# Linear attention on one core: the numerator head by head on 64-row halves, and Q one feature tile a step

## The chip, the cores and the metric

The kernel runs on one core of a Trainium2 chip. Its time is the device time of one execution in microseconds (us). The names of the engines: TensorE multiplies matrices (PE in the profile, PEld for its weight loads), VectorE is DVE, ScalarE is ACT, GpSimd is POOL, SyncE issues the DMAs (SP). A matmul's *stationary* operand is loaded into the 128x128 array as weights, and its *moving* operand streams through; the result goes to PSUM, which has banks of 512 float32 values per partition.

## The reference

A decoder layer in three parts: linear attention, cross attention with rotary positions, and a feed-forward with 4-bit weights. Only the first is touched. It works on x of 16 batches x 128 tokens x 512 features, with 32 heads of 64:

```
h = layernorm(x)                                   # per token, 512 features
q = relu(h @ Wq), k = relu(h @ Wk), v = h @ Wv     # 32 heads of 64
kv      = sum over tokens of k (x) v               # 64 x 64 per batch and head
key_sum = sum over tokens of k                     # 64 per batch and head
out = (q @ kv) / clip(q . key_sum, 1e-6)           # per token and head
x = x + out @ Wo + bo
```

## The kernel before

The attention handles the 32 heads in 8 groups of 4 heads (256 features, two *pairs* of heads, or two feature tiles of 128) and, inside a group, the 16 batches. One (group, batch) is a *step*: 8 x 16 = 128 steps. The code unrolls two groups (STEPS = 32) and repeats that four times: once as `steps(0, True)`, with the layer norm worked in, and three times in a loop. Float32 accuracy of the projections comes from splitting operands into a high and a low part and adding three products (`matmul_split`, lines 50 to 52); the products of K with V, the numerator and the transposes are single float32 matmuls.

TensorE runs a software pipeline. In its iteration s it does, in this order: every fourth iteration, the products of Q for four batches (two feature tiles, each 4 x 3 products of 512 columns, into the two banks of `q_ps`); the K and V projection of step s (12 products, line 349, into one of two banks of `kv_ps`); the kvm group of step s-1 (line 359: per head V^T-with-ones by K, four matmuls of 65 columns, each on 64 *columns* of the array, odd heads on the upper half, into one bank); the numerator of step s-2 (line 369: two matmuls, one for each pair of heads); two transposes of the scaled output rows of step s-3 (line 382); and the output projection of step s-4 (6 products). The 65th column of a head carries the denominator, since V has a column of ones.

A numerator matmul multiplies a pair's 128 features of Q (stationary, 128 tokens wide) by `kv_diag`, a block diagonal of the pair's two 64x65 blocks with zeros beside them: 130 columns, of which each head uses its own 65. The zeros are set once by GpSimd, and VectorE copies the two blocks (line 440, two copies of 64 partitions, one per diagonal place).

VectorE's iteration s: the copies of kvm of step s-1; for step s-2 the clip of the denominator, the reciprocal and the scaling (lines 446, 449, 452); the low part of the transposed output of step s-3 (line 457); the addition into x for step s-4 (line 464). ScalarE copies Q (both tiles every fourth iteration, with relu, line 294), K (relu) and V, and the high part of the transposed output. Every hand-over has a semaphore of its own, and the order on each engine is the order of the code. In the first four iterations of the first pass, layer norm of the next four batches stands between the steps: ScalarE normalises them after it has copied K and V (`ln.scalar`), TensorE transposes, ScalarE takes the high part and VectorE the low.

Of the kernel before, what the change touches and what calls it, by code (L numbers as in the profile page):

```python
# [16 lines left out]
F32 = mybir.dt.float32  # L17
# [5 lines left out]
ALU = mybir.AluOpType  # L23
ACT = mybir.ActivationFunctionType
AX_X = mybir.AxisListType.X

P = 128
# [5 lines left out]
def done(n):  # L33

    return START + 1 + n
# [103 lines left out]
def linear_attention(nc, x, stats, ident, ones, minus_half, x_dram, Wq, Wk, Wv, Wo, bo):  # L143
# [6 lines left out]
    KT = D // P  # L150
    NB = x.shape[1]
    HD = 64
# [3 lines left out]
    AUG = HD + 1  # L156
    with ExitStack() as ctx:
# [15 lines left out]
        kv_diag = [sb(f"kv_diag{i}", [P, PAIRS, 2 * AUG], F32) for i in range(2)]  # L173
        denom = [sb(f"denom{i}", [P, HG, 1], F32) for i in range(2)]
        inv = [sb(f"inv{i}", [P, HG, 1], F32) for i in range(2)]
# [4 lines left out]
        q_ps = ps("q_ps", [P, 2, 512], F32)  # L180
        kv_ps = ps("kv_ps", [P, 2, 512], F32)
        kvm_ps = ps("kvm_ps", [P, 512], F32)
        num_ps = ps("num_ps", [P, 512], F32)
# [3 lines left out]
        ln_ps = [t[:, :, :].rearrange("p h (k t) -> p h k t", k=KT) for t in (q_ps, last_ps, last_ps, last_ps)]  # L187
        num_heads = num_ps[:, 0:HG * AUG].rearrange("p (h e) -> p h e", h=HG)
# [7 lines left out]
        ones_set, zeros_set = sem("ones_set"), sem("zeros_set")  # L196
# [45 lines left out]
        def _(pool):  # L242
# [3 lines left out]
            for i in range(2):  # L246

                pool.memset(kv_diag[i][:, :, :], 0.0).then_inc(zeros_set, 1)
# [25 lines left out]
        def _(act):  # L274
# [11 lines left out]
            def steps(it, first):  # L286
                n0 = it * STEPS
                for s in range(STEPS + 3):
                    if s % 4 == 0 and s < STEPS:
                        blk = it * (STEPS // 4) + s // 4  # L290
                        act.wait_ge(num_done, done(blk * 4 - 5))
                        for f in range(PAIRS):
                            act.wait_ge(q_done, done(blk * 2 + f))
                            act.activation(q_cols[s // 4 % 2][:, f, :], q_ps[:, f, :], ACT.Relu)\  # L294
                                .then_inc(q_copied, 1)
# [26 lines left out]
        def _(pe):  # L322
# [3 lines left out]
            def steps(it, first):  # L326
                n0 = it * STEPS
                for s in range(STEPS + 4):
# [4 lines left out]
                    if s % 4 == 0 and s < STEPS:  # L333

                        w, blk, tok = wq[s // NB], it * (STEPS // 4) + s // 4, s % NB * P
                        pe.wait_ge(q_copied, done(blk * 2 - 1))
                        for f in range(PAIRS):
                            for k in range(KT):
                                mm = matmul_split(pe, q_ps[:, f, :], [w[i][:, k, f * P:(f + 1) * P] for i in range(2)],
                                                  [h_cols[i][:, k, tok:tok + 4 * P] for i in range(2)], k == 0, k == KT - 1)  # L340
                            mm.then_inc(q_done, 1)
# [20 lines left out]
                    if 2 <= s < STEPS + 2:  # L362

                        n, p, sl = n0 + s - 2, (s - 2) % 2, s - 2
                        pe.wait_ge(kvm_placed, done(n))
                        pe.wait_ge(q_copied, done((it * (STEPS // 4) + sl // 4) * 2 + 1))
                        pe.wait_ge(o_scaled, done(n - 1))
                        for j in range(PAIRS):
                            mm = pe.matmul(num_ps[:, j * 2 * AUG:(j + 1) * 2 * AUG],  # L369
                                           q_cols[sl // 4 % 2][:, j, sl % 4 * P:(sl % 4 + 1) * P],  # L370
                                           kv_diag[p][:, j, :], start=True, stop=True)
                        mm.then_inc(num_done, 1)
# [28 lines left out]
        def _(dve):  # L401
# [18 lines left out]
            dve.wait_ge(zeros_set, 2)  # L420
            ln.factors(dve, 1)

            def steps(it, first):
                n0 = it * STEPS
                for s in range(1, STEPS + 5):
# [8 lines left out]
                    if s < STEPS + 1:  # L434
                        n, p = n0 + s - 1, (s - 1) % 2
                        dve.wait_ge(kvm_done, done(n))
                        dve.wait_ge(num_done, done(n - 2))
                        for e in range(2):
                            at = slice(HD * e, HD * (e + 1))
                            ins = dve.tensor_copy(kv_diag[p][at, :, AUG * e:AUG * (e + 1)],  # L440
                                                  kvm_ps[at, 0:PAIRS * AUG].rearrange("p (j e) -> p j e", j=PAIRS))
                        ins.then_inc(kvm_placed, 1)
                    if 2 <= s < STEPS + 2:
                        n, p = n0 + s - 2, (s - 2) % 2
                        dve.wait_ge(num_done, done(n))
                        dve.tensor_scalar(denom[p][:, :, :], num_heads[:, :, HD:AUG], 1e-6, None,
                                          ALU.max).then_inc(den_clipped, 1)
                        dve.wait_ge(den_clipped, done(n))
                        dve.reciprocal(inv[p][:, :, :], denom[p][:, :, :]).then_inc(den_inverted, 1)
# [1277 lines left out]
```

## Time and profile before

| What | Value |
|---|---|
| three runs | 1817.74, 1815.78, 1810.32 us (median 1815.78) |
| the profiled execution | 1809.32 us, of which its span 1807.4 us |
| TensorE busy | 1670.6 us, 92% of the span |
| TensorE weight loads busy | 1316.1 us, 73% |
| VectorE busy | 810.1 us, 45% |
| ScalarE busy | 563.8 us, 31% |
| GpSimd busy | 369.6 us, 20% |
| attention stage | from the start to about 918 us of the span |

How to read it: a share is a mean over three stages. TensorE's products are recorded with their whole latency, so that neighbouring records overlap; how far apart two starts lie is what a product costs. The clock of TensorE that was granted is shown as a share of 2.4 GHz. A float32 matmul leaves two records of a weight load and two of a product; a float32r one leaves one of each.

### The profile page before, as it was taken

To read this page: it belongs to the slowest core of one execution; us is meant where nothing else is said; L and a number is where in the kernel's file an instruction comes from. 1 tells how busy PE (TensorE), PEld (TensorE's weight loads), DVE (VectorE), ACT (ScalarE), POOL (GpSimd) and SP (SyncE) were. 2 spreads that over 40 slices of the span, in tenths; PEclk is the share of its full clock that TensorE was granted. 3 is DMA by queue.
4 is the path that set the end of the run, shared out by engine and by line. 5 is a ranking of instruction groups with operands and counts; after the bars stand their busy time and mean duration, and the time that the engine had idled before them with its cause. 6 is when DMAs were issued, how large, how long until landed. Compare 5 with 4: busy or idle time off the path is not lost. (4 is left out here: it accounts for less than half of the span.)

```text
span 1807.4 us, 27942 instructions
## 1 busy us (share of the span) xinstructions
PE 1670.6 (92%) x10174; PEld 1316.1 (73%) x10174; DVE 810.1 (45%) x1764; ACT 563.8 (31%) x1137; POOL 369.6 (20%) x257
## 2 busy tenths in 40 slices
PE   5999999999999999999947999999976899999996
PEld 3788878888788887888836777777755677777774
DVE  5433333333333433333356666666535444454445
ACT  3321112221121211212223555555534332233223
POOL 1803020030300303000025444434201111111112
PEclk9999999999999999999977899999887999999999
DMA  4200101000000100000020000000000000000002
GB/s 145 89 6 1 48 1 47 1 33 16 30 19 1 47 1 2 1 1 1 1 85 7 9 8 7 7 7 5 3 2 10 3 3 3 2 4 2 0 0 93
DMA packets 35241, 33.90 MB, mean 19 GB/s; under 512 B 12095, under 2 KB 27466, under 8 KB 35150
## 3 DMA queue, kind: packets, MB, share of 16 engines
q1 hardware_dynamic: 35150, 32.60, 5.5%
q8 instruction: 68, 1.11, 0.2%
q14 instruction: 23, 0.19, 0.0%
HBM read 27.87 MB, written 4.19 MB: 18 GB/s over the span
## 5 line engine op out<-in xcount | busy, mean ns | idle before, releaser
L440 DVE COPY a_kv_diag<-a_kvm_ps 64x130 f32<-64x130 f32 x256 | 74.3, 290 | 482.7 <-PE a_kvm_ps L359 480.9
L1525 DVE TENSOR_TENSOR c_y<-c_y,c_ps_y 128x512 f32<-128x512 f32 x164 | 108.6, 684 | 183.5 <-PE c_ps_y L52 183.3
L300 ACT ACTIVATE a_k_rows<-a_kv_ps 128x256 f32<-128x256 f32 x128 | 49.2, 384 | 411.3 <-PE a_kv_ps L52 411.3
L1508 POOL TENSOR_TENSOR c_h_colsl<-c_h,c_h_colsh 128x512 fp32r<-128x512 f32 x44 | 57.3, 1302 | 351.8 <-ACT c_h_colsh L1460 351.8
L464 DVE TENSOR_TENSOR x<-x,a_last_ps 128x512 f32<-128x512 f32 x128 | 88.0, 688 | 68.3 <-PE a_last_ps L52 68.3
L995 DVE TENSOR_REDUCE b_row_max<-b_ps_l 128x8 f32<-128x1024 f32 x64 | 78.0, 1218 | 81.9 <-PE b_ps_l L692 81.9
L50 PE MATMUL a_kv_ps<-a_wkv0h,a_h_colsh 128*128 128x512 f32 x256 | 101.1, 395 | 0.0
L294 ACT ACTIVATE a_q_cols<-a_q_ps 128x512 f32<-128x512 f32 x64 | 38.3, 598 | 200.1 <-PE a_q_ps L52 200.1
L51 PE MATMUL a_kv_ps<-a_wkv0l,a_h_colsh 128*128 128x512 f32 x256 | 100.1, 391 | 0.0
L52 PE MATMUL a_kv_ps<-a_wkv0h,a_h_colsl 128*128 128x512 f32 x256 | 100.0, 391 | 0.0
L50 PE MATMUL a_kv_ps<-a_wkv1h,a_h_colsh 128*128 128x512 f32 x256 | 99.6, 389 | 0.0
L51 PE MATMUL a_kv_ps<-a_wkv1l,a_h_colsh 128*128 128x512 f32 x256 | 99.6, 389 | 0.0
L52 PE MATMUL a_kv_ps<-a_wkv1h,a_h_colsl 128*128 128x512 f32 x256 | 99.5, 389 | 0.0
L369 PE MATMUL a_num_ps<-a_kv_diag,a_q_cols 128*128 128x130 f32 x512 | 91.0, 300 | 0.0
L1088 POOL TENSOR_TENSOR b_work<-b_work,b_tables_now 128x512 f32<-128x512 f32 x32 | 41.9, 1309 | 185.1 <-DVE b_tables_now L961 158.2
L1457 ACT ACTIVATE c_silu<-c_ps_g 128x512 f32<-128x512 f32 x44 | 26.4, 599 | 158.9 <-PE c_ps_u L52 158.9
L871 ACT ACTIVATE b_work<-b_ps_t 128x1024 f32<-128x1024 f32 x64 | 65.7, 1026 | 31.7 <-PE b_ps_t L708 31.3
L369 PEld LDWEIGHTS a_num_ps<-a_kv_diag,a_q_cols 128*128 128x128 f32 x512 | 67.1, 189 | 8.9
L359 PEld LDWEIGHTS a_kvm_ps<-a_v_rows,a_k_rows 128*64 128x64 f32 x1024 | 40.3, 136 | 45.2 <-issue 45.2
L260 POOL TENSOR_TENSOR a_wq0h<-a_wq_raw,ones 128x1024 fp32r<-128x1024 f32 x3 | 5.7, 1895 | 307.6 <-PE a_last_ps L52 307.6
L1460 ACT ACTIVATE c_h_colsh<-c_h 128x512 fp32r<-128x512 f32 x44 | 27.8, 633 | 106.4 <-DVE c_h L1515 106.4
L359 PE MATMUL a_kvm_ps<-a_v_rows,a_k_rows 128*64 128x65 f32 x1024 | 58.0, 234 | 0.0
(289 smaller groups left out, 4270.6 us busy)
## 6 DMA issues: line engine op xcount, KB each, us to landing
x<-in_x SPq DMA_DIRECT2D x4, 1024.0 KB, 11.3
a_wq_raw<-in_L_attn_Wq SPq DMA_DIRECT2D x8, 512.0 KB, 3.5
a_wkv_raw<-in_L_attn_Wk SPq DMA_DIRECT2D x8, 512.0 KB, 4.6
a_wkv_raw<-in_L_attn_Wv SPq DMA_DIRECT2D x8, 512.0 KB, 6.3
a_wo_raw<-in_L_attn_Wo SPq DMA_DIRECT2D x8, 512.0 KB, 7.4
out_x<-x SPq DMA_DIRECT2D x4, 1024.0 KB, 4.4
b_ctx_rows<-in_ctx SPq DMA_DIRECT2D x16, 128.0 KB, 2.0
b_work<-in_L_xattn_Wq SPq DMA_DIRECT2D x1, 1024.0 KB, 6.5
```

What stands on the lines that cost most here:

```text
L50: pe.matmul(out, stationary[0], moving[0], start=first, stop=False)
L51: pe.matmul(out, stationary[0], moving[1], start=False, stop=False)
L52: return pe.matmul(out, stationary[1], moving[0], start=False, stop=last)
L300: act.activation(k_rows[p][:, :], kv_ps[:, p, 0:GW], ACT.Relu)
L359: mm = pe.matmul(kvm_ps[HD * (h % 2):HD * (h % 2 + 1), h // 2 * AUG:(h // 2 + 1) * AUG], k_rows[p][:, h * HD:(h + 1) * HD], v_rows[p][:, h ...
L369: mm = pe.matmul(num_ps[:, j * 2 * AUG:(j + 1) * 2 * AUG], q_cols[sl // 4 % 2][:, j, sl % 4 * P:(sl % 4 + 1) * P], kv_diag[p][:, j, :], st ...
L440: ins = dve.tensor_copy(kv_diag[p][at, :, AUG * e:AUG * (e + 1)], kvm_ps[at, 0:PAIRS * AUG].rearrange("p (j e) -> p j e", j=PAIRS))
L464: dve.tensor_tensor(x[:, b, :], x[:, b, :], y_ps[:, :], ALU.add).then_inc(y_added, 1)
L871: act.activation(self.probs[c % 2][:, :, :], self.ps_t[:, :, :], ACT.Exp, scale=1.0 / math.sqrt(self.HD))\
L995: dve.tensor_reduce(self.row_max[:, :, 4 * c:4 * c + 4], self.ps_l[:, :, :].rearrange("p (r i) k -> p r i k", r=2), AX_X, ALU.max).then_in ...
L1508: pool.tensor_tensor(self.h_cols[1][:, tb * 512:(tb + 1) * 512], self.h[tb % 2][:, :], self.h_cols[0][:, tb * 512:(tb + 1) * 512].bitcast( ...
L1525: ins = dve.tensor_tensor(self.y[:, t, :], self.y[:, t, :], self.ps_y[:, t % 2, :], ALU.add)
```

## The change

In the numerator the block diagonal goes. `kv_heads` holds the pair's two 64x65 blocks one below the other, so that a single copy of 128 partitions takes them from PSUM, and no zeros are set. The numerator of a step becomes four matmuls, one for each head, each with 64 rows (contraction over the head's own 64 features) and 65 columns; the even heads use the upper 64 rows of the array and write to one bank of `num_ps`, the odd heads the lower 64 rows and the other bank. The denominator, its reciprocal and the scaled rows are addressed as (half, pair) in place of (head).

`num_ps` needs two banks now; one is taken from `q_ps`. So Q's two feature tiles share one bank: the first tile is multiplied in iteration s % 4 == 0, the second in the next, and ScalarE copies each in its iteration. The layer norm of the first four batches uses `num_ps` in place of `q_ps`.

```diff
-        kv_diag = [sb(f"kv_diag{i}", [P, PAIRS, 2 * AUG], F32) for i in range(2)]
+        kv_heads = [sb(f"kv_heads{i}", [P, PAIRS, AUG], F32) for i in range(2)]
...
-        q_ps = ps("q_ps", [P, 2, 512], F32)
+        q_ps = ps("q_ps", [P, 512], F32)
-        num_ps = ps("num_ps", [P, 512], F32)
+        num_ps = ps("num_ps", [P, 2, 512], F32)
...
 ScalarE
-                    if s % 4 == 0 and s < STEPS:
-                        blk = it * (STEPS // 4) + s // 4
+                    if s % 4 < PAIRS and s < STEPS:
+                        blk, f = it * (STEPS // 4) + s // 4, s % 4
                         act.wait_ge(num_done, done(blk * 4 - 5))
-                        for f in range(PAIRS):
-                            act.wait_ge(q_done, done(blk * 2 + f))
-                            act.activation(q_cols[s // 4 % 2][:, f, :], q_ps[:, f, :], ACT.Relu)\
-                                .then_inc(q_copied, 1)
+                        act.wait_ge(q_done, done(blk * 2 + f))
+                        act.activation(q_cols[s // 4 % 2][:, f, :], q_ps[:, :], ACT.Relu).then_inc(q_copied, 1)
...
 TensorE
-                    if s % 4 == 0 and s < STEPS:
-                        w, blk, tok = wq[s // NB], it * (STEPS // 4) + s // 4, s % NB * P
-                        pe.wait_ge(q_copied, done(blk * 2 - 1))
-                        for f in range(PAIRS):
-                            for k in range(KT):
-                                mm = matmul_split(pe, q_ps[:, f, :], ...)
-                            mm.then_inc(q_done, 1)
+                    if s % 4 < PAIRS and s < STEPS:
+                        f = s % 4
+                        w, blk, tok = wq[s // NB], it * (STEPS // 4) + s // 4, s // 4 * 4 % NB * P
+                        pe.wait_ge(q_copied, done(blk * 2 + f - 1))
+                        for k in range(KT):
+                            mm = matmul_split(pe, q_ps[:, :], ...)
+                        mm.then_inc(q_done, 1)
...
-                        for j in range(PAIRS):
-                            mm = pe.matmul(num_ps[:, j * 2 * AUG:(j + 1) * 2 * AUG],
-                                           q_cols[sl // 4 % 2][:, j, sl % 4 * P:(sl % 4 + 1) * P],
-                                           kv_diag[p][:, j, :], start=True, stop=True)
+                        for h in range(HG):
+                            j, rows = h // 2, slice(HD * (h % 2), HD * (h % 2 + 1))
+                            mm = pe.matmul(num_ps[:, h % 2, j * AUG:(j + 1) * AUG],
+                                           q_cols[sl // 4 % 2][rows, j, sl % 4 * P:(sl % 4 + 1) * P],
+                                           kv_heads[p][rows, j, :], start=True, stop=True)
...
 VectorE
-                        for e in range(2):
-                            at = slice(HD * e, HD * (e + 1))
-                            ins = dve.tensor_copy(kv_diag[p][at, :, AUG * e:AUG * (e + 1)],
-                                                  kvm_ps[at, 0:PAIRS * AUG].rearrange("p (j e) -> p j e", j=PAIRS))
-                        ins.then_inc(kvm_placed, 1)
+                        dve.tensor_copy(kv_heads[p][:, :, :],
+                                        kvm_ps[:, 0:PAIRS * AUG].rearrange("p (j e) -> p j e", j=PAIRS))\
+                            .then_inc(kvm_placed, 1)
...
-                        dve.tensor_tensor(o_rows[p][:, :, :], num_heads[:, :, 0:HD],
-                                          inv[p][:, :, :].to_broadcast([P, HG, HD]), ALU.mult).then_inc(o_scaled, 1)
+                        dve.tensor_tensor(o_rows[p][:, :, :].rearrange("p (j r) e -> p r j e", r=2),
+                                          num_heads[:, :, :, 0:HD],
+                                          inv[p][:, :, :, :].to_broadcast([P, 2, PAIRS, HD]), ALU.mult).then_inc(o_scaled, 1)
```

TensorE from the kvm group of an ordinary step to its output projection, before (`a_last_ps` holds the transposed rows and the output projection, line 382 is the transposes, lines 50 and 51 the first output products):

```order
L359 MATMUL a_kvm_ps<-a_v_rows,a_k_rows 64x65 x4
L369 MATMUL a_num_ps<-a_kv_diag,a_q_cols 128x130 x2
L382 MATMUL a_last_ps<-ident,a_o_rows 128x128 x2
L50 MATMUL a_last_ps<-a_wo0h,a_o_cols0h 128x512
L51 MATMUL a_last_ps<-a_wo0l,a_o_cols0h 128x512
L52 MATMUL a_last_ps<-a_wo0h,a_o_cols0l 128x512
```

The same place after (lines 354, 365 and 378 are the former 359, 369 and 382):

```order
L354 MATMUL a_kvm_ps<-a_v_rows,a_k_rows 64x65 x4
L365 MATMUL a_num_ps<-a_kv_heads,a_q_cols 128x65 x4
L378 MATMUL a_last_ps<-ident,a_o_rows 128x128 x2
L50 MATMUL a_last_ps<-a_wo0h,a_o_cols0h 128x512
L51 MATMUL a_last_ps<-a_wo0l,a_o_cols0h 128x512
L52 MATMUL a_last_ps<-a_wo0h,a_o_cols0l 128x512
```

Two matmuls of 130 columns have become four of 65; what stands before and behind them is the same.

TensorE in the prologue, around the first layer norm transposes between the steps (line 117), before:

```order
L51 MATMUL a_kv_ps<-a_wkv0l,a_h_colsh 128x512
L52 MATMUL a_kv_ps<-a_wkv0h,a_h_colsl 128x512
L117 MATMUL a_last_ps<-ident,a_ln_normed 128x128 x16
L50 MATMUL a_kv_ps<-a_wkv0h,a_h_colsh 128x512
L51 MATMUL a_kv_ps<-a_wkv0l,a_h_colsh 128x512
```

and after:

```order
L51 MATMUL a_kv_ps<-a_wkv0l,a_h_colsh 128x512
L52 MATMUL a_kv_ps<-a_wkv0h,a_h_colsl 128x512
L117 MATMUL a_last_ps<-ident,a_ln_normed 128x128 x16
L50 MATMUL a_q_ps<-a_h_colsh,a_wq0h 128x512
L51 MATMUL a_q_ps<-a_h_colsl,a_wq0h 128x512
```

The twelve products of Q's second tile, which stood ahead of the first kv group, now stand behind these transposes, ahead of the second.

ScalarE at the same place, the difference of the two (line 294 has become 290, lines 300 and 301 are 295 and 296; `a_q_cols` is Q, `a_ln_normed` the next batches of the layer norm):

```order
 L108 ACTIVATE a_h_colsh<-a_last_ps 128x4x128 x2
-L300 ACTIVATE a_k_rows<-a_kv_ps 128x256
-L301 ACTIVATE a_v_rows<-a_kv_ps 128x4x64
+L290 ACTIVATE a_q_cols<-a_q_ps 128x512
+L295 ACTIVATE a_k_rows<-a_kv_ps 128x256
+L296 ACTIVATE a_v_rows<-a_kv_ps 128x4x64
 L104 ACTIVATE a_ln_normed<-x,a_ln_shift,a_ln_rstd 128x512 x2
```

The copy of Q's second tile has come down from ahead of the first copies of K and V to ahead of the second.

## Rows read from the trace of the kernel before

**Rows 1.** The page, busy us (share of the span) xinstructions of each engine.
```profile
PE 1670.6 (92%) x10174; PEld 1316.1 (73%) x10174; DVE 810.1 (45%) x1764; ACT 563.8 (31%) x1137; POOL 369.6 (20%) x257
```

**Rows 2.** Stretches: start:end, length, busy us (count) per engine, clock, DMA.
```profile
34.00:37.40 3.40, 3.30 (x12) 2.64 (x13) 1.88 (x3) 2.18 (x4) 0.00 (x0) 0.50 0.00 0
60.00:250.00 190.00, 190.00 (x1082) 152.86 (x1082) 68.06 (x203) 37.97 (x99) 38.81 (x17) 1.00 0.10 34
```

**Rows 3.** The waits, 60 to 250 us: who waited for whom, us, times, longest.
```profile
DVE a_kv_diag L440 <- PE a_kvm_ps L359: 104.6, 28, 7.9
...
PEld a_kvm_ps L359 <- issue: 10.2, 29, 0.4
```

**Rows 4.** The page's groups: line, engine, shapes, count | busy, mean ns.
```profile
L440 DVE COPY a_kv_diag<-a_kvm_ps 64x130 f32<-64x130 f32 x256 | 74.3, 290 | 482.7 <-PE a_kvm_ps L359 480.9
...
L294 ACT ACTIVATE a_q_cols<-a_q_ps 128x512 f32<-128x512 f32 x64 | 38.3, 598 | 200.1 <-PE a_q_ps L52 200.1
...
L369 PE MATMUL a_num_ps<-a_kv_diag,a_q_cols 128*128 128x130 f32 x512 | 91.0, 300 | 0.0
...
L369 PEld LDWEIGHTS a_num_ps<-a_kv_diag,a_q_cols 128*128 128x128 f32 x512 | 67.1, 189 | 8.9
L359 PEld LDWEIGHTS a_kvm_ps<-a_v_rows,a_k_rows 128*64 128x64 f32 x1024 | 40.3, 136 | 45.2 <-issue 45.2
```

**Rows 5.** Order of time, TensorE's products, one step: start us, us, engine.
```profile
503.68 0.39 PE L50 MATMUL a_kv_ps<-a_wkv0h,a_h_colsh 128*128 128x512 f32 x1
...
506.17 0.39 PE L52 MATMUL a_kv_ps<-a_wkv0h,a_h_colsl 128*128 128x512 f32 x1
...
507.42 0.38 PE L382 MATMUL a_last_ps<-ident,a_o_rows 128*128 128x128 f32 x2
507.56 0.48 PE L50 MATMUL a_last_ps<-a_wo0h,a_o_cols0h 128*128 128x512 f32 x1
```

**Rows 6.** The same step, TensorE's weight loads.
```profile
506.49 0.31 PEld L359 LDWEIGHTS a_kvm_ps<-a_v_rows,a_k_rows 128*64 128x64 f32 x8 [0.35 <-issue]
506.87 0.52 PEld L369 LDWEIGHTS a_num_ps<-a_kv_diag,a_q_cols 128*128 128x128 f32 x4
507.31 0.14 PEld L382 LDWEIGHTS a_last_ps<-ident,a_o_rows 128*128 128x128 f32 x1
```

**Rows 7.** Weight loads in the cross attention, half-array logits and what follows.
```profile
1076.15 0.52 PEld L692 LDWEIGHTS b_ps_l<-b_k_cols,b_q_cols 64*128 64x128 f32 x8
1076.74 0.26 PEld L719 LDWEIGHTS b_ps_o<-b_work,b_values 128*32 128x32 f32 x11
```

**Rows 8.** Weight loads there, half-array logits followed by whole-array transposes.
```profile
1011.60 0.55 PEld L692 LDWEIGHTS b_ps_l<-b_k_cols,b_q_cols 64*128 64x128 f32 x8
1012.22 0.22 PEld L676 LDWEIGHTS b_ps_s<-b_ident_r,b_q_slots 128*128 128x128 f32 x2
```

**Rows 9.** TensorE's products in the tail of a pass of the step loop.
```profile
250.97 0.47 PE L50 MATMUL a_last_ps<-a_wo1h,a_o_cols1h 128*128 128x512 f32 x1 [0.21 <-DVE x L464]
```

**Rows 10.** VectorE's scaling in the step of rows 5.
```profile
508.03 0.42 DVE L452 TENSOR_TENSOR a_o_rows<-a_num_ps,a_inv 128x256 f32<-128x256 f32 x1
```

**Rows 11.** TensorE in the prologue: layer norm transposes, then the products of kv 1.
```profile
33.97 2.27 PE L117 MATMUL a_last_ps<-ident,a_ln_normed 128*128 128x128 f32 x8 [0.81 <-DVE a_h_colsl L139]
...
36.47 0.63 PE L51 MATMUL a_kv_ps<-a_wkv0l,a_h_colsh 128*128 128x512 f32 x1
36.89 0.62 PE L52 MATMUL a_kv_ps<-a_wkv0h,a_h_colsl 128*128 128x512 f32 x1
```

**Rows 12.** VectorE in the prologue: variances of later batches, first subtraction of batch 4.
```profile
30.65 0.17 DVE L89 TENSOR_SCALAR a_ln_var_eps<-a_ln_mean_var 128x4 f32<-128x4 f32 x1
33.13 0.69 DVE L139 TENSOR_TENSOR a_h_colsl<-a_last_ps,a_h_colsh 128x512 fp32r<-128x512 f32 x1 [2.31 <-ACT a_h_colsh L108]
```

**Rows 13.** ScalarE in the prologue: normalisation of batches 4 and 5.
```profile
30.94 1.51 ACT L104 ACTIVATE a_ln_normed<-x,a_ln_shift,a_ln_rstd 128x512 f32<-128x512 f32 x2
```

More of the change, by code:

```diff
@@ L172, in linear_attention @@
         v_rows = [sb(f"v_rows{i}", [P, HG, AUG], F32) for i in range(2)]
-        kv_diag = [sb(f"kv_diag{i}", [P, PAIRS, 2 * AUG], F32) for i in range(2)]
-        denom = [sb(f"denom{i}", [P, HG, 1], F32) for i in range(2)]
-        inv = [sb(f"inv{i}", [P, HG, 1], F32) for i in range(2)]
+        kv_heads = [sb(f"kv_heads{i}", [P, PAIRS, AUG], F32) for i in range(2)]
+        denom = [sb(f"denom{i}", [P, 2, PAIRS, 1], F32) for i in range(2)]
+        inv = [sb(f"inv{i}", [P, 2, PAIRS, 1], F32) for i in range(2)]
         o_rows = [sb(f"o_rows{i}", [P, HG, HD], F32) for i in range(2)]
@@ L178, in linear_attention @@
         bias = sb("bias", [P, D], F32)
-        q_ps = ps("q_ps", [P, 2, 512], F32)
+        q_ps = ps("q_ps", [P, 512], F32)
         kv_ps = ps("kv_ps", [P, 2, 512], F32)
         kvm_ps = ps("kvm_ps", [P, 512], F32)
-        num_ps = ps("num_ps", [P, 512], F32)
+        num_ps = ps("num_ps", [P, 2, 512], F32)
         last_ps = ps("last_ps", [P, 2, 512], F32)
         turn_ps, y_ps = last_ps[:, 0, :], last_ps[:, 1, :]
-        ln_ps = [t[:, :, :].rearrange("p h (k t) -> p h k t", k=KT) for t in (q_ps, last_ps, last_ps, last_ps)]
-        num_heads = num_ps[:, 0:HG * AUG].rearrange("p (h e) -> p h e", h=HG)
+        ln_ps = [t[:, :, :].rearrange("p h (k t) -> p h k t", k=KT) for t in (num_ps, last_ps, last_ps, last_ps)]
+        num_heads = num_ps[:, :, 0:PAIRS * AUG].rearrange("p r (j e) -> p r j e", j=PAIRS)
         ln = LayerNorm(sb, sem, "ln_", x, stats, h_cols, ident, minus_half)
@@ L195, in linear_attention @@
         first_hi = sem("first_hi")
-        ones_set, zeros_set = sem("ones_set"), sem("zeros_set")
+        ones_set = sem("ones_set")
         hi_split, weights_ready = sem("hi_split"), sem("weights_ready")
@@ L245, in _ @@
                 pool.memset(v_rows[i][:, :, HD:AUG], 1.0).then_inc(ones_set, 1)
-            for i in range(2):
-                pool.memset(kv_diag[i][:, :, :], 0.0).then_inc(zeros_set, 1)
             for q in range(4):
@@ L332, in steps @@
                         pe.wait_ge(ln.lo_done, s + 4)
-                    if s % 4 == 0 and s < STEPS:
-                        w, blk, tok = wq[s // NB], it * (STEPS // 4) + s // 4, s % NB * P
-                        pe.wait_ge(q_copied, done(blk * 2 - 1))
-                        for f in range(PAIRS):
-                            for k in range(KT):
-                                mm = matmul_split(pe, q_ps[:, f, :], [w[i][:, k, f * P:(f + 1) * P] for i in range(2)],
-                                                  [h_cols[i][:, k, tok:tok + 4 * P] for i in range(2)], k == 0, k == KT - 1)
-                            mm.then_inc(q_done, 1)
+                    if s % 4 < PAIRS and s < STEPS:
[3 more added lines that the diff above has]
+                        for k in range(KT):
+                            mm = matmul_split(pe, q_ps[:, :], [w[i][:, k, f * P:(f + 1) * P] for i in range(2)],
+                                              [h_cols[i][:, k, tok:tok + 4 * P] for i in range(2)], k == 0, k == KT - 1)
+                        mm.then_inc(q_done, 1)
                     if s < STEPS:
@@ L419, in _ @@
             measure(1)
-            dve.wait_ge(zeros_set, 2)
             ln.factors(dve, 1)
@@ L445, in steps @@
                         dve.wait_ge(num_done, done(n))
-                        dve.tensor_scalar(denom[p][:, :, :], num_heads[:, :, HD:AUG], 1e-6, None,
+                        dve.tensor_scalar(denom[p][:, :, :, :], num_heads[:, :, :, HD:AUG], 1e-6, None,
                                           ALU.max).then_inc(den_clipped, 1)
                         dve.wait_ge(den_clipped, done(n))
-                        dve.reciprocal(inv[p][:, :, :], denom[p][:, :, :]).then_inc(den_inverted, 1)
+                        dve.reciprocal(inv[p][:, :, :, :], denom[p][:, :, :, :]).then_inc(den_inverted, 1)
                         dve.wait_ge(den_inverted, done(n))
                         dve.wait_ge(o_turned, done(n - 2))
-                        dve.tensor_tensor(o_rows[p][:, :, :], num_heads[:, :, 0:HD],
-                                          inv[p][:, :, :].to_broadcast([P, HG, HD]), ALU.mult).then_inc(o_scaled, 1)
+                        dve.tensor_tensor(o_rows[p][:, :, :].rearrange("p (j r) e -> p r j e", r=2),
+                                          num_heads[:, :, :, 0:HD],
+                                          inv[p][:, :, :, :].to_broadcast([P, 2, PAIRS, HD]), ALU.mult).then_inc(o_scaled, 1)
                     if 3 <= s < STEPS + 3:
```

## The prediction, written before the changed kernel ran

> **What bounds the kernel now.** I read the busy shares first. TensorE multiplies in 92% of the 1807.4 us span; VectorE, the next, is busy in 45% of it [rows 1]. A share over three stages can mislead, so I then cut out the attention stage. From 60 to 250 us TensorE is busy for all of 190.00 us with the clock granted at 1.00 (2.4 GHz) [rows 2]. In the list of waits of that stretch no TensorE product waits for another engine. VectorE, ScalarE and GpSimd wait for TensorE, and the one TensorE row is its weight loads in front of the kvm group, 29 times 0.35 us, ended by "issue" and not by another engine [rows 3]. So in this stage time is what TensorE needs to get through its own list. An edit there is worth what it does to the spacing of loads and products, 128 times over; work saved elsewhere is worth nothing.
>
> Next I took one step apart. "Busy" rows overlap (each product is shown with its latency), so the spacing of starts is what counts, not the durations. The kvm group's loads start at 506.49, the numerator's at 506.87, the transposes' at 507.31 [rows 6], the first transpose at 507.42, the first product of the output at 507.56 [rows 5].
>
> **The numerator group itself.** Now: 2 float32 matmuls, recorded as two load and product pairs each (x512 in 128 steps [rows 4]). 4 loads of 128 columns take 0.52 us from first start to last end; they start 0.11 us apart, since (0.52 - 0.19) / 3 = 0.11 [rows 4, 6]. The products of 130 columns have the same spacing (four in the 0.55 us from the first load to the first transpose, the first load included) [rows 5, 6]. So loading and streaming now cost alike, and hide one another.
> After: 4 matmuls of 65 columns on 64 rows, 8 pairs. The columns streamed per product halve, but each load still has 128 columns (128 tokens of Q). The same shape exists in the cross attention: line 692 loads 64x128 weights, on row halves in turn, into two banks. 8 such loads take 0.52 us [rows 7], exactly what 4 full ones take in the numerator now. That is, two halves load side by side, and a pair costs the 0.11 us of one full load. Line 692 is single pass, the numerator two; that two-pass matmuls also go side by side is seen in the kvm group, 8 loads on two column halves in 0.31 us with 0.14 us each [rows 4, 6]. So the new group's 8 loads take 0.44 us of spacing, as now: **0 us**. The halved streaming hides under loads that did not shrink. Bounds of this term: if loads of halves shrank like kvm's, minus 0.06 us a step; if they went one by one, plus 0.44 us (both below).
>
> **Leaving the group.** This is the term that decides. Now the transposes' first load starts while the numerator's last product streams (507.31, where the fourth load ended), and the first transpose follows at 507.42: 0.55 us after the numerator's first load [rows 5, 6]. Numerator, transposes, output and projections all use the whole array. Wherever the shape changes, the next load starts late: from the last kv product to the first kvm load, 506.17 to 506.49, it is 0.32 us, where two whole-array products stand (506.17 - 503.68) / 11 = 0.23 us apart and a load starts with the product before it [rows 5, 6]. After line 692's eight half loads the next group's first load starts 0.59 us after their first (1076.15 to 1076.74) [rows 7]. Before line 676, a whole-array transpose, it is 0.62 us (1011.60 to 1012.22), and there the eight loads themselves took 0.55 us and not 0.52, the same lag behind them [rows 8]. In the numerator now it is 0.44 us [rows 6]. The load then has no product to hide under and costs 0.11 us before the first transpose. New: 0.59 + 0.11 = 0.70 us against 0.55 us, **plus 0.15 us a step**, to which the rows' rounding gives 0.01 us either way. The change into the numerator (kvm on column halves to row halves) costs what it costs now (kvm halves to whole array): both are changes.
> The Trainium skill ("TensorEngine Tiling (Array Packing)", Key Properties) says that changing the tiling mode drains the engine while moving among tiles of one mode does not. The gaps of [rows 7, 8] agree. By that rule this change costs a drain more in each step, since kvm to numerator was a change of mode already and numerator to transposes becomes one; without it this term would be nothing, which is rival 2.
>
> How many steps pay: 128 numerators. In each of 4 passes of the step loop one numerator lies in the tail, where the output product then waits for VectorE's addition anyway (250.97, idle 0.21 us) [rows 9]: those 4 absorb it. One more stands in the prologue ahead of layer norm transposes that wait for ScalarE. 123 x 0.15 = **18.5 us**.
>
> **VectorE.** Two copies of 64 partitions, 290 ns each, become one of 128 partitions and 130 elements, about 0.3 us less per step [rows 4]. No memset any more. The clip, reciprocal and scaling read two banks with the same element counts; the scaling, the longest, takes 0.42 us now [rows 10]. All of it lies beside TensorE: the numerator of a step reads what was copied a step before, and the transposes read what was scaled a step before; VectorE, busy 68.06 of 190.00 us there, is never waited for [rows 2, 3]. **0 us**, and if the strided scaling took twice its 0.42 us it still would be.
>
> **Q, one tile a step.** The same 24 products in every fourth step become 12 and 12, none added. The one bank is free again one ScalarE copy (598 ns) after the first 12; a kv group of 12 products lies between, 12 x 0.23 = 2.7 us [rows 4, 5]. The second tile is copied during the kv products of step 1 and first read in step 2. In the loop **0 us**; without that cover it would be at most 0.6 us in 32 blocks, 19 us.
> In the prologue it is not neutral. ScalarE's first normalisation (30.94) comes after the copies of kv 0 [rows 13], and those come 2.7 us earlier. VectorE then is the later one: its variances of the next batches end at 30.65 + 0.17 = 30.82 whatever is done, and its first subtraction, at 33.13 now, can follow there, so the transposes end 2.3 us earlier [rows 12]. Then the second Q tile must be done: plus 2.7 us, net plus 0.4. Those transposes are light work for TensorE, and the clock granted after them was 0.50 (1.2 GHz), 34.00 to 37.40, 0.42 us a product (36.47 to 36.89) instead of 0.23 [rows 2, 11]. There will be 24 products behind them and less light work ahead; a half-speed stretch as long as the present one costs about 3.4 / 2 = 1.7 us. I take **plus 1.5 us**, from -1 (one stretch less) to +4 (two more).
>
> **Sum.** 18.5 + 1.5 = 20.0 us. The profiled execution took 1809.32 us (1807.4 of them the span), so 1829.3 by its own scale. It was the fastest of the four executions known; the three others have the median 1815.78, and the mean of the four is 1813.3. 1813.3 + 20.0 gives **1833 us**.
>
> **Rivals.**
> 1. *Halves load one by one* in float32 with row halves. 8 x 0.11 = 0.88 instead of 0.44 us, plus the 0.15: 0.59 x 123 = 73 us, time 1813.3 + 73 + 1.5 = 1888. For it: no row shows two-pass matmuls on row halves. Against: two passes on column halves and one pass on row halves both pair up [rows 6, 7]. 8%.
> 2. *Not slower: returning to the whole array is free* for these transposes, or is hidden by work queued. Place: the lag behind the last half load. Then nothing is left but the prologue, 1813.3 + 1.5 = 1815 (same). It decides if the transposes' load starts within 0.45 us of the numerator's first load. Against: two different successors show the lag [rows 7, 8]. 6%.
> 3. *Faster: the half loads shrink*, spacing 0.055 us a pair like kvm's. Then first load to next group's load 0.38 as for kvm (506.49 to 506.87), plus 0.11 = 0.49 against 0.55: minus 0.06 x 123 = -7.4, time 1813.3 - 7.4 + 1.5 = 1807, or more if VectorE's shorter copy helped too. For it: kvm's 0.31 us for 8 loads [rows 6]. Against: those have 64 columns, and with 128 columns the same count takes 0.52 [rows 7]. 5%. The Trainium skill ("TensorEngine Tiling (Array Packing)", Theoretical Speedup) gives up to 2x where one small dimension is 64 or less, which is this rival; the loads of [rows 7] do not bear it out.
>
> My case has the other 81%, own range 1824 to 1845: runs of one kernel spread by 7 us here, the change cost by 0.01 us (1.2 us), the prologue by -2.5 to +2.5, and the cross attention's clock steps may fall otherwise by some us. The range I give is 1823 to 1847; above and below it lie rivals 1 to 3. About 0.5% (9 us) is what a measurement of this kernel tells from no change: faster 3% (the better half of rival 3), same 10% (rival 2, the rest of rival 3 and the low end), slower 87%.
>
> **What would show it.** Numerator: 8 load records in about 0.52 us, in pairs a few ns apart. First numerator load to first transpose load 0.59 us instead of 0.44. From a step's first kv product to its first output product 4.03 us instead of 3.88 (503.68 to 507.56 [rows 5]). In the waits of 60 to 250 us still no TensorE product behind VectorE or ScalarE; the weight load of the transposes appears there as ended by "issue". VectorE's copy once a step. The attention stage ends about 20 us later and the two other stages keep their length. Wrong would be: 0.88 us of loads (rival 1), a transposes' load inside the numerator (rival 2), 0.3 us of loads (rival 3), or Q products waiting for the copy of the tile before.

## The result: 0.85% slower, and the profile after

| | runs | median us | ratio to before, 95% interval |
|---|---|---|---|
| before | 4 | 1814.55 (1810.32 to 1817.74) | |
| changed | 4 | 1829.58 (1827.5 to 1832.42) | 1.0085 [1.0059, 1.0111] |
| changed, later on another occasion | 7 | 1825.32 (1813.2 to 1825.66) | 1.0064 [1.0043, 1.0084] |

The ratios are each to the kernel before as it ran on the same occasion (the later median there is 1811.74). By these medians the changed kernel is 13.6 to 15.0 us slower. 1833 us was forecast, with a range of 1823 to 1847. Its profiled execution took 1827.5 us, its span 1825.7 us. The busy shares, as in [rows 1]:

```profile
PE 1688.4 (92%) x10686; PEld 1322.3 (72%) x10686; DVE 778.4 (43%) x1636; ACT 565.0 (31%) x1137; POOL 369.3 (20%) x255
```

TensorE is the bound as before, VectorE has become lighter by 32 us, and that bought nothing. The numerator and its neighbours in the list of groups (line, engine, operation, names, shapes, count | busy us, mean ns | idle before), as in [rows 4]:

```profile
L365 PE MATMUL a_num_ps<-a_kv_heads,a_q_cols 64*128 64x65 f32 x1024 | 84.8, 284 | 0.0
...
L365 PEld LDWEIGHTS a_num_ps<-a_kv_heads,a_q_cols 64*128 64x128 f32 x1024 | 67.0, 186 | 10.0 <-issue 1.4
...
L433 DVE COPY a_kv_heads<-a_kvm_ps 128x130 f32<-128x130 f32 x128 | 37.6, 294 | 488.4 <-PE a_kvm_ps L354 488.4
...
L378 PEld LDWEIGHTS a_last_ps<-ident,a_o_rows 128*128 128x128 f32 x256 | 26.0, 140 | 9.0
```

The numerator now has 1024 loads of 64x128 and 1024 products of 65 columns in place of 512 and 512 of 130. Summed busy time misleads here: the loads are 67.0 us "busy" as they were, with twice the count, because two of them run at a time. One step in order of time, products (to be held against [rows 5]):

```profile
75.27 0.39 PE L52 MATMUL a_kv_ps<-a_wkv0h,a_h_colsl 128*128 128x512 f32 x1
75.59 0.45 PE L354 MATMUL a_kvm_ps<-a_v_rows,a_k_rows 128*64 128x65 f32 x8
75.97 0.66 PE L365 MATMUL a_num_ps<-a_kv_heads,a_q_cols 64*128 64x65 f32 x8
76.57 0.44 PE L378 MATMUL a_last_ps<-ident,a_o_rows 128*128 128x128 f32 x2
76.76 0.48 PE L50 MATMUL a_last_ps<-a_wo0h,a_o_cols0h 128*128 128x512 f32 x1
```

and its weight loads ([rows 6]):

```profile
75.59 0.31 PEld L354 LDWEIGHTS a_kvm_ps<-a_v_rows,a_k_rows 128*64 128x64 f32 x8 [0.35 <-issue]
75.97 0.52 PEld L365 LDWEIGHTS a_num_ps<-a_kv_heads,a_q_cols 64*128 64x128 f32 x8
76.56 0.20 PEld L378 LDWEIGHTS a_last_ps<-ident,a_o_rows 128*128 128x128 f32 x2
76.73 0.19 PEld L50 LDWEIGHTS a_last_ps<-a_wo0h,a_o_cols0h 128*128 128x128 f32 x1
```

Eight loads take 0.52 us, just as four did. The transposes' first load starts 0.59 us after the numerator's first, instead of 0.44. But the first output product follows the numerator's first by 0.79 us (75.97 to 76.76) instead of 0.69 (506.87 to 507.56): the step grew by 0.10 us and not by 0.15. The transposes' two loads show why. They now take 0.20 us from first start to last end, where each takes 0.14 us: the second starts 0.06 us after the first, so that is how long the first was in the open. A transpose also differs from the other float32 matmuls in that it leaves one record and not two (x256 for two in each of 128 steps).

In the loop TensorE still waits for no other engine. The waits from 60 to 250 us (who waited for whom, us, times, longest):

```profile
DVE a_kv_heads L433 <- PE a_kvm_ps L354: 104.8, 28, 5.2
...
PEld a_kvm_ps L354 <- issue: 10.2, 29, 0.4
...
DVE a_denom L439 <- PE a_num_ps L365: 8.4, 28, 0.3
```

Only VectorE has a new one. Its copy ends earlier, so it waits 0.3 us a step for the numerator. The row that was expected for the transposes' load does not appear here. Their idle time stands in the groups above (L378 PEld, 9.0 us, or 0.07 us a step) without a cause. In the kernel before it was 0.5 us:

```profile
L382 PEld LDWEIGHTS a_last_ps<-ident,a_o_rows 128*128 128x128 f32 x256 | 32.2, 140 | 0.5
```

### The profile page after: what moved, and what is told of

Same layout as the page of the kernel before. It is cut to its first block and busy times, and to the rows that moved or that the text cites. A ratio compares the mean times of both kernels' runs of the same rounds, so it can differ in the third digit from the quotient of the medians.

```text
span 1825.7 us, 28867 instructions
## 1 busy us (share of the span) xinstructions
PE 1688.4 (92%) x10686; PEld 1322.3 (72%) x10686; DVE 778.4 (43%) x1636; ACT 565.0 (31%) x1137; POOL 369.3 (20%) x255
## 5 line engine op out<-in xcount | busy, mean ns | idle before, releaser
L433 DVE COPY a_kv_heads<-a_kvm_ps 128x130 f32<-128x130 f32 x128 | 37.6, 294 | 488.4 <-PE a_kvm_ps L354 488.4
L365 PE MATMUL a_num_ps<-a_kv_heads,a_q_cols 64*128 64x65 f32 x1024 | 84.8, 284 | 0.0
L365 PEld LDWEIGHTS a_num_ps<-a_kv_heads,a_q_cols 64*128 64x128 f32 x1024 | 67.0, 186 | 10.0 <-issue 1.4
L354 PEld LDWEIGHTS a_kvm_ps<-a_v_rows,a_k_rows 128*64 128x64 f32 x1024 | 40.2, 136 | 45.1 <-issue 45.1
L50 PE MATMUL a_q_ps<-a_h_colsh,a_wq0h 128*128 128x512 f32 x128 | 52.9, 414 | 7.8 <-issue 6.2
```

The lines of the kernel that those rows point to most:

```text
L50: pe.matmul(out, stationary[0], moving[0], start=first, stop=False)
L354: mm = pe.matmul(kvm_ps[HD * (h % 2):HD * (h % 2 + 1), h // 2 * AUG:(h // 2 + 1) * AUG], k_rows[p][:, h * HD:(h + 1) * HD], v_rows[p][:, h ...
L365: mm = pe.matmul(num_ps[:, h % 2, j * AUG:(j + 1) * AUG], q_cols[sl // 4 % 2][rows, j, sl % 4 * P:(sl % 4 + 1) * P], kv_heads[p][rows, j, ...
```

## The experiments

To compare the kernels I use one number throughout: the time from the start of the last kv product of a step to the start of its first output product. In between lie kvm, numerator and transposes, the part of the step that these kernels differ in. It is 1.39 us before (506.17 to 507.56, [rows 5]) and 1.49 us after (75.27 to 76.76). 123 steps pay for it.

**Is it repeatable, and where are the other microseconds?** In the first profiles the attention grew by about 13 us and the two untouched stages by about 6.

> The changed kernel once more, unaltered. In its first profile the attention stage ended at 930.3 us instead of 918.2 (12.1 us more), and the two untouched stages behind it took 895.4 us instead of 889.2 (6.2 us more). Theory A: those 6.2 us are the clock steps of the cross attention falling otherwise in one execution; then the stages behind the attention take another length here, 886 to 897 us, while the attention stage ends within 1 us of 930.3. Theory B: the untouched stages became longer for good (code or data moved); then they take 895 us here again. Per step both expect the numerator's first product to the output's first at 0.79 us.

Measured: 1825.32 us, ratio 1.0064 [1.0043, 1.0084], the last output product at 930.2, and 893.4 us behind it. Neither theory is excluded by that, so both kernels were profiled again later:

> The kernel before, unaltered, for a second profile. Open is whether the two untouched stages behind the attention are longer in the changed kernel. So far they took 889.6, 886.5, 890.3 and 887.3 us in four kernels with the block diagonal numerator (mean 888.4) and 889.7 to 895.1 us in six with the numerator on row halves (mean 892.7). Theory A (clock steps that fall by chance): anything from 886 to 896 here too. Theory B (a real 4 us): 886 to 891 again.

> The kernel before a third time. Same question as the second profile: theory A allows 886 to 896 us behind the attention, theory B 886 to 891. The first kv group of the second block of four starts anywhere from 60.9 to 64.6 us if the prologue's half speed stretches fall by chance.

> The changed kernel a third time. Theory A: 886 to 896 us behind the attention; theory B: 890 to 896. The attention stage ends at 930 to 932 us in both.

Measured: 1813.3, 1810.33 and 1827.63 us. Behind the attention stand 894.0 and 892.2 us in the unaltered kernel before, and 892.2 in the changed one. A real 4 us allowed the former at most 891; **theory B falls**. The attention of the third profile of the changed kernel ended later than the 930 to 932 us that were expected (its last output product starts at 933.7). VectorE's additions into x mark the first output and the end of the attention (count, durations, first and last start), in the kernel before, first and second profile:

```profile
L464 DVE TENSOR_TENSOR x<-x,a_last_ps x128: 686/687/690, 70.2 to 918.2; 128x512 f32<-128x512 f32 x128
```

```profile
L464 DVE TENSOR_TENSOR x<-x,a_last_ps x128: 686/687/690, 71.2 to 917.7; 128x512 f32<-128x512 f32 x128
```

and in the changed kernel, three profiles:

```profile
L458 DVE TENSOR_TENSOR x<-x,a_last_ps x128: 686/689/689, 64.9 to 931.0; 128x512 f32<-128x512 f32 x128
```

```profile
L458 DVE TENSOR_TENSOR x<-x,a_last_ps x128: 686/687/689, 69.1 to 930.7; 128x512 f32<-128x512 f32 x128
```

```profile
L458 DVE TENSOR_TENSOR x<-x,a_last_ps x128: 686/687/689, 69.6 to 934.1; 128x512 f32<-128x512 f32 x128
```

In a third profile of the kernel before the last one starts at 916.7 us. The last starts differ by 12.5 to 17.4 us between the kernels. The first starts of the changed kernel are 64.9, 69.1 and 69.6: one program, and its prologue varies by almost 5 us. Most of that is the granted clock: the stretch at 0.53 over 7.20 us that is shown below for the second profile costs about 3.4 us where TensorE has work. Stretches of TensorE in the first profile of the changed kernel (start:end, length, busy (count), clock, DMA):

```profile
60.00:250.00 190.00, 190.00 (x1185) 1.00 0.09 29
31.00:37.40 6.40, 5.56 (x28) 1.00 0.00 1
44.00:48.00 4.00, 3.98 (x31) 1.00 0.00 0
480.00:488.00 8.00, 5.94 (x14) 0.57 0.01 4
```

and in its second:

```profile
31.00:37.40 6.40, 5.04 (x27) 1.00 0.00 1
43.00:50.20 7.20, 6.02 (x19) 0.53 0.01 2
480.00:488.00 8.00, 5.00 (x21) 1.00 0.01 4
```

The first ran the prologue without a half speed stretch after 24 us (clock 1.00 in 31.00:37.40 and 44.00:48.00) and got one at a pass boundary near 480. The second got its stretch at 43 us and ran the boundary at 1.00.

The recorded clock also says what lies beyond the 12 us that the trace explains. Span times mean granted clock is the time that an execution would take at full clock, roughly, since it also scales time in which TensorE had nothing to do. Its median is 1749.0 us for the seven later executions of the changed kernel and 1736.8 for the kernel before of that occasion: 12.2 us apart, where the times are 13.6 apart. It bears on single executions too. One of the seven took 1813.2 us, 10 us less than any other, with a mean granted clock of 0.967 where the others had 0.959 to 0.962.

**Which part of the change costs?** Q's part alone, on the kernel before (the numerator stays in one bank, with the block diagonal):

```diff
-        q_ps = ps("q_ps", [P, 2, 512], F32)
-        num_ps = ps("num_ps", [P, 512], F32)
+        q_ps = ps("q_ps", [P, 512], F32)
+        num_2 = ps("num_ps", [P, 2, 512], F32)
+        num_ps = num_2[:, 0, :]
...
```

Q's products and copies are those of the changed kernel.

> Only Q's part of the change on the kernel before: one feature tile an iteration through one bank; numerator, block diagonal and copies as before. Theory A (the prologue's gain is Q's): the second Q tile behind the first layer norm transposes keeps TensorE working, the two half speed stretches of the prologue (kv 1 and kv 2) vanish, the Q products of the second block of four start 2.8 us earlier than 59.04; time 2.8 us under the kernel before. Theory B (it came from VectorE's shorter copies or the rest of the new numerator): start at 59.0, no difference in time. A third: if single-bank Q makes products wait for ScalarE's copy, up to 19 us slower.

Measured: 1811.2 against 1811.74 us, ratio 1.0003 [0.9989, 1.0018]. The interval reaches from 2 us less to 3.3 us more, so the 2.8 us of theory A are not there. In its profile the second block of Q starts at 58.10 us, between the 56.3 of theory A and the 59.0 of theory B; in the unaltered kernel before it starts at 59.04, 60.03 and 58.87. Nor are waits of Q's products for ScalarE's copy of the single bank. Within that interval Q's placing is neutral, in the prologue too.

The other way round, the changed kernel with both Q tiles in one iteration:

```diff
+                    if s % 4 == 0 and s < STEPS:
+                        q_tile(0)
...
+                    if s % 4 == 0 and s < STEPS:
+                        q_tile(1)
```

Between the two stand the kv products of the step.

> The changed kernel with the second Q tile multiplied in the same iteration as the first, right behind the kv group (the bank is free by then), so that only the place of 12 products in every four steps differs. Theory A: in the prologue the layer norm transposes are again followed by a kv group alone, the half speed stretches come back, the second block of Q starts at 59.1 and not 56.3; 2.8 us slower than the changed kernel, about 1832. Theory B (the prologue gain is the new numerator's): no difference to the changed kernel, 1829.6. In the loop both expect 0.79 us from the numerator's first product to the output's first.

Measured: 1820.41 us, ratio 1.0049 [1.0031, 1.0067], the last addition at 930.8 us, as in the changed kernel. Theory A, 2.8 us slower, falls. By medians this kernel is 4.9 us faster than the changed one, which neither theory has; its attention ends no earlier, and the intervals of the two ratios overlap (1.0043 to 1.0067). Span times mean granted clock is 1749.3 us in it and 1749.0 in the changed kernel, so the difference is about what the clock would explain. Whether the order of work brought the better clock stays open.

So the cost is the numerator's part.

**Is it the change of shape?** This kernel takes a change of shape *away* from the kernel before, at the kvm group, at the price of twice the multiplications there:

```diff
-                        for h in range(HG):
-                            mm = pe.matmul(kvm_ps[HD * (h % 2):HD * (h % 2 + 1), h // 2 * AUG:(h // 2 + 1) * AUG],
-                                           k_rows[p][:, h * HD:(h + 1) * HD], v_rows[p][:, h, :], start=True, stop=True)
+                        for j in range(PAIRS):
+                            mm = pe.matmul(kvm_ps[:, j * 2 * AUG:(j + 1) * 2 * AUG], k_rows[p][:, j * P:(j + 1) * P],
+                                           v_rows[p][:, 2 * j:2 * j + 2, :].rearrange("p h e -> p (h e)"), start=True, stop=True)
```

VectorE copies the two diagonal blocks out of each pair's 128x130 result.

> The kernel before, but with one group fewer that changes the array's shape: kvm as two matmuls of a pair's 128 K features (whole array) by the pair's 130 V columns, in place of four on column halves; the blocks across heads are computed and not used. Theory A (what costs are the changes of shape, each with an idle lag and a load in the open): last kv product to the first kvm product 0.23 instead of 0.32 us, four products at 0.11 us, numerator right behind; from the last kv product to the first numerator product that streams 0.67 instead of 0.81 us, 0.14 us less a step, 17 to 18 us faster than the kernel before, 1797. Theory B (the lags are those of the semaphore waits and of float32 weights, not of the shape): they stay, and the kvm group's own products grow from 0.23 + 0.05 to 0.44 us: 0.15 us a step more, 19 us slower, 1834.

Measured: 1792.03 us, ratio 0.9901 [0.9882, 0.9919], the last addition at 899.1 us. Products of one step:

```profile
93.20 0.39 PE L52 MATMUL a_kv_ps<-a_wkv0h,a_h_colsl 128*128 128x512 f32 x1
93.43 0.61 PE L358 MATMUL a_kvm_ps<-a_v_rows,a_k_rows 128*128 128x130 f32 x4
93.88 0.61 PE L368 MATMUL a_num_ps<-a_kv_diag,a_q_cols 128*128 128x130 f32 x4
94.32 0.38 PE L381 MATMUL a_last_ps<-ident,a_o_rows 128*128 128x128 f32 x2
94.46 0.47 PE L50 MATMUL a_last_ps<-a_wo0h,a_o_cols0h 128*128 128x512 f32 x1
```

and its loads:

```profile
93.20 0.64 PEld L358 LDWEIGHTS a_kvm_ps<-a_v_rows,a_k_rows 128*128 128x128 f32 x4
93.77 0.52 PEld L368 LDWEIGHTS a_num_ps<-a_kv_diag,a_q_cols 128*128 128x128 f32 x4
94.21 0.25 PEld L381 LDWEIGHTS a_last_ps<-ident,a_o_rows 128*128 128x128 f32 x2
```

kvm follows the last kv product after 0.23 us, not 0.32, and the numerator's loads start within kvm. 93.20 to 94.46 is 1.26 us against 1.39. **Theory A holds**: the whole array, with half of its work thrown away, beats the fitting tiles, since each group of another shape pays on entering and on leaving. The Trainium skill ("TensorEngine Tiling (Array Packing)", When to Use Tiling) has column tiles where the stationary operand has 64 columns or fewer, as K has for one head. In this step the measurement is against it: with the column tiles the kernel takes 1811.74 us and without them 1792.03, because the groups around them use the whole array.

The same edit on the changed kernel leaves the row-half numerator as the only group of another shape:

> The changed kernel with kvm on the whole array as in kvm_whole. The row-half numerator is then the only group of another shape, with a change before and one behind it. Theory A (the changes cost): against kvm_whole (1792) entry costs an idle lag of 0.1 and a load in the open of 0.11 us, exit 0.1 us as in the changed kernel: from the last kvm product's start to the first output product's 0.99 instead of 0.69 us, 0.3 us a step, 37 us, time 1829. Theory B (the row-half numerator has a fixed price of 0.10 us a step over the block diagonal, wherever it stands): 1792 + 12 = 1804.

Measured: 1830.69 us, ratio 1.0105 [1.0073, 1.0138].

```profile
149.37 0.39 PE L52 MATMUL a_kv_ps<-a_wkv1h,a_h_colsl 128*128 128x512 f32 x1
149.60 0.61 PE L353 MATMUL a_kvm_ps<-a_v_rows,a_k_rows 128*128 128x130 f32 x4
150.13 0.66 PE L364 MATMUL a_num_ps<-a_kv_heads,a_q_cols 64*128 64x65 f32 x8
150.73 0.44 PE L377 MATMUL a_last_ps<-ident,a_o_rows 128*128 128x128 f32 x2
150.92 0.48 PE L50 MATMUL a_last_ps<-a_wo0h,a_o_cols0h 128*128 128x512 f32 x1
```

149.93, where the last kvm product starts (the group is recorded from 149.60 to 150.21 and one product is 0.27 us), to 150.92 is 0.99 us, as theory A had it. From the last kv product (149.37) it is 1.55 us against 1.26 in kvm_whole. The price of the row halves is not a fixed 0.10 us. It is 0.3 us where the neighbours on both sides are whole-array groups. It was only 0.10 us in the changed kernel because the entry was already paid there, for the change from kvm to the old numerator.

**Are loads the measure, and must neighbours sit on different rows?** As many matmuls as in the changed kernel, but on the whole array:

```diff
-                            mm = pe.matmul(num_ps[:, j * 2 * AUG:(j + 1) * 2 * AUG], ..., kv_diag[p][:, j, :], ...)
+                            mm = pe.matmul(num_ps[:, h * AUG:(h + 1) * AUG], ...,
+                                           kv_diag[p][:, j, AUG * e:AUG * (e + 1)], ...)
```

> The kernel before with its numerator as four matmuls of 65 columns on the whole array, each with one half of the block diagonal: as many matmuls and streamed columns as in the changed kernel, but no row halves and no change of shape behind it. Theory A (the numerator's spacing is that of its loads): eight loads at 0.11 us, 0.88 us instead of 0.44, 0.44 us a step more, 54 us over the kernel before, about 1866, and the transposes right behind as before. Theory B (it is that of the streamed columns): 0.44 us as before, 1812.

Measured, in two runs: 1857.76 us, ratio 1.0255 [1.0212, 1.0298]. Its loads:

```profile
154.21 0.97 PEld L370 LDWEIGHTS a_num_ps<-a_kv_diag,a_q_cols 128*128 128x128 f32 x8
155.04 0.26 PEld L383 LDWEIGHTS a_last_ps<-ident,a_o_rows 128*128 128x128 f32 x2
```

Eight loads take 0.97 us and the transposes' load starts 0.83 us after the first. 65 columns instead of 130 saved nothing, so the loads set the pace, and the row halves do give the loads back.

> The changed kernel with the four head matmuls of the numerator in the order 0, 2, 1, 3, so that two on the same 64 rows follow one another before the other rows get work. Theory A (side by side loading needs neighbours in the list on different rows): the eight loads take up to 0.9 us instead of 0.52, 0.3 to 0.44 us a step more, 37 to 54 us over the changed kernel, 1862 to 1879. Theory B (each half of the array has a queue of its own, order does not matter): 0.52 us of loads and the changed kernel's time.

Measured: 1823.16 us, ratio 1.0058 [1.0032, 1.0084], the changed kernel's within the interval. Theory A falls:

```profile
157.69 0.53 PEld L365 LDWEIGHTS a_num_ps<-a_kv_heads,a_q_cols 64*128 64x128 f32 x8
158.29 0.20 PEld L378 LDWEIGHTS a_last_ps<-ident,a_o_rows 128*128 128x128 f32 x2
```

0.53 us for the eight loads with heads 0 and 2 (upper rows) ahead of 1 and 3 (lower). The order in the list does not decide whether two halves load side by side.

**Why 0.10 and not 0.15 us?** The output projection moved between numerator and transposes:

> The changed kernel with the output projection of the older step between numerator and transposes, so that the first load after the numerator is one of a projection and not of a transpose. In the changed kernel the transposes' load is in the open for 0.06 us, where the forecast had 0.11. Theory A (it is the transposes' loads that are short; a load of another matmul takes 0.11): after the numerator the first projection product streams 0.05 us later than a transpose did, the step is 0.05 us longer than the changed kernel's, 6 us in all, about 1831. Theory B (0.06 us is what any first load after a change of shape shows): no difference to the changed kernel, 1825.

Measured: 1844.72 us, ratio 1.0189 [1.0153, 1.0225]. The loads:

```profile
154.77 0.52 PEld L365 LDWEIGHTS a_num_ps<-a_kv_heads,a_q_cols 64*128 64x128 f32 x8
155.36 0.19 PEld L50 LDWEIGHTS a_last_ps<-a_wo0h,a_o_cols1h 128*128 128x128 f32 x1
155.47 0.19 PEld L51 LDWEIGHTS a_last_ps<-a_wo0l,a_o_cols1h 128*128 128x128 f32 x1
```

The projection's first load starts 0.59 us after the numerator's first, as the transposes' does in the changed kernel: the lag is the same with either successor. But it stands 0.11 us in the open (155.36 to 155.47), a transpose's 0.06 us. Theory A is right on that. Its time is too small, since the order brings a wait that I had not priced. Products waiting for VectorE's addition, 60 to 960 us, first in this kernel, then in the changed one:

```profile
PE a_last_ps L50 <- DVE x L458: 19.6, 16, 1.6
```

```profile
PE a_last_ps L50 <- DVE x L458: 6.1, 8, 0.9
```

These are the tails of the four passes, where projection follows projection. The waits add 13.5 us; with 6 us for the loads that is about all of the 19 us above the changed kernel's 1825.

**Both parts that pay nothing, together:**

> kvm on the whole array and Q one tile an iteration, together. Theory A (Q's part is neutral): the time of kvm_whole, 1792 us, within 3 us. Theory B (Q's placing helps the prologue by one half speed stretch): 1789 to 1790.

Measured: 1792.49 us, ratio 0.9887 [0.9868, 0.9906]. That agrees with theory A; the 2 to 3 us of theory B cannot be told from it. kvm_whole, the simpler of the two, is the version that beats both kernels, by 20 us and by 33 us of medians.

The runs on one scale (us in one step from the last kv product to the first output product, times 123, beside the difference of medians to the kernel before of the same occasion):

| kernel | groups of another shape | us | worked out | measured |
|---|---|---|---|---|
| before | kvm | 1.39 | | |
| changed | kvm, numerator | 1.49 | +12 | +13.6 and +15.0 |
| heads_kvm_whole | numerator | 1.55 | +20 | +18.1 |
| kvm_whole | none | 1.26 | -16 | -19.7 |
| heads_whole | kvm | 1.79 | +49 | +45.1 |

The last two columns differ by 1 to 4 us. One step's rows do not hold the clock stretches of the execution, and the tails of the passes are counted only roughly.

## Why the prediction was right, and where it was not

- *What bounds the kernel*: held. TensorE's own list sets the time; 32 us less of VectorE changed nothing.
- *The numerator group itself, 0 us*: held. Eight half loads take 0.52 us, read ahead of time from the logits of the cross attention [rows 7]. heads_whole shows rival 1's price where loads do not pair up: 45 us measured for what was put at 0.44 us a step, itself 0.40 us.
- *Leaving the group*: the mechanism held, the size was off. 0.15 us a step was forecast, 0.10 measured, so 12 instead of 18.5 us. The step that failed is "costs 0.11 us before the first transpose". 0.11 us was the spacing of the numerator's loads, taken for a load of another kind. The rows at hand had a hint: the transposes' loads are recorded with 0.14 us [rows 6], the numerator's with 0.189 [rows 4], the same 0.05 us less.
- *Entering the group costs what it did*: held. The numerator's first load starts 0.38 us after kvm's in both (75.59 to 75.97, 506.49 to 506.87).
- *VectorE, Q in the loop, 0 us*: held, the latter by q_split.
- *Q in the prologue, plus 1.5 us*: fell, as a mechanism. I read one execution's half speed stretch as a property of the order of work. It stood at 34.00:37.40 with clock 0.50 [rows 2]; in the second and the third profile of the same kernel the clock there is 1.00. In three profiles of the changed kernel the prologue varies by almost 5 us, and Q's part alone measures between -2 and +3.3 us. The right entry was 0 with a range.
- *Sum*: the terms come to 12 us by the trace, against 20.0 forecast, and the medians lie 15.0 us apart. That the measured 1829.58 lies only 3 us below the forecast is in part luck. The main term was 6 us too large and the prologue's 1.5 us were not there; against them stand 3 us by which the medians differ more than the trace explains, and 1 us by which the kernel before came out slower (1814.55) than the 1813.3 that the sum began with. The attention stage ended 12.5 to 17.4 us later, not 20.
- *Rivals 2 and 3*: the transposes' load starts 0.59 us after the numerator's first, not within 0.45, and the half loads did not shrink.

## What to carry to other kernels

Before a group of matmuls is fitted to halves of the array, count the changes of shape, each with an idle lag and a first load in the open, and compare loads and not streamed columns: halves that load side by side only make good the loads that they add. In a step that goes back and forth between shapes, computing the unused blocks on the whole array was the faster choice, by 20 us here. A stretch at half clock in one profile is no term of a sum until a second profile of the same program shows it at the same place.

## What the runs showed of the hardware that was not expected

- The weight load of a float32 transpose stands in the open for 0.06 us, that of a projection for 0.11, both of 128x128 (76.56 and its 0.20 us for two; 155.36 to 155.47). Loads of a numerator start 0.11 us apart as well (93.77 to 94.21 for four).
- Two halves of the array load side by side in whichever order the list has them (heads_0213, 0.53 us for eight).
- One program's granted clock falls to 0.53 or 0.57 in different places in different executions (43.00:50.20 or 480.00:488.00). The sum can come out alike (1827.5 and 1827.63 us for the first and the third profile) or not: among the seven later executions the mean granted clock was 0.967 once and 0.959 to 0.962 otherwise, 1813.2 us against 1823.43 to 1825.66.
